# Mixture attention in a fused transformer block: scores over a band of 94 relative positions, and output products per token tile

### What does this kernel compute?

```python
h = concatenate([tok(x), txt], axis=1)
h = h + attn(layernorm(h))
h = h + ffn_block(layernorm(h))          # x = res + _moa(ln1(h)); x + _moe_ffn(ln2(x))

def _moa(x, gate_w, q_w, q_b, k_w, k_b, v_w, v_b, o_w, o_b, rel_table):
    gates = _topk_gates(x @ gate_w, 2)                       # [b, q, e], 8 experts
    q = (einsum('bsd,edh->bseh', x, q_w) + q_b) * HD ** -0.5
    k = x @ k_w + k_b
    v = x @ v_w + v_b
    scores = einsum('bqeh,bkh->beqk', q, k)
    rel_s = einsum('bqeh,rh->beqr', q, rel_table)            # 129 relative positions
    rel_idx = clip(pos[None, :] - pos[:, None], -64, 64) + 64
    scores = scores + take_along_axis(rel_s, rel_idx[None, None], axis=-1)
    p = softmax(scores, axis=-1)
    ctx = einsum('beqk,bkh->bqeh', p, v)
    out = einsum('bqeh,ehd,bqe->bqd', ctx, o_w, gates)
    return out + einsum('bqe,ed->bqd', gates, o_b)
```

### Which lines change?

The queries are ordered position first, expert second, so that a tile of 14 positions x 8 experts has 112 rows; six tiles start at the positions 0, 27, 54, 13, 40, 67 of a sequence (neighbours overlap by one position). A tile needs only the 94 relative positions that its 14 positions can reach with 81 keys. One product now gives 94 columns of keys (81 used) and a band of 94 relative scores, 188 columns together. The keys of the four sequences and the relative table share one tile, which the product reads as two pieces. The band is written to memory and read back as before. The order of the stage changes on all engines: expert units stand between the scores, the patch embedding of the next group is split, the second normalisation is later, and the output product of a token tile follows as soon as its sequences are ready; the context products of the last two sequences share a bank.

```diff
-KW = T + RW                                   # 81 + 161
+QW = 14
+Q0 = [27 * i + 13 * h for h in range(2) for i in range(3)]
+NW = T + QW - 1
+KW = 2 * NW                                   # 2 * 94
 PT = 108
+P2 = EA * QW                                  # 112
-FILL_LN, FILL_S2 = 7, 4
+FILL_PROJ, FILL_LN = 2, 6
...
-        krel = sb("krel", [128, NB, KW])
+        krel = sb("krel", [128, GT + RW])
...
 sync: rel_back(b)
-                    for e, q, tile, row, rows in PIECES:
-                        skewed = bass.AP(tensor=rel_dram, offset=(b * EA * T + e * T + q) * RW + T - 1 - q,
-                                         ap=[[RW - 1, rows], [EA // 2 * T * RW, 2], [1, T]])
+                    for i in range(NP):
+                        skewed = bass.AP(tensor=rel_dram, offset=(b * NP + i) * P2 * NW + QW - 1,
+                                         ap=[[EA * NW - 1, QW], [NW, EA], [1, T]])
...
-                        sp.wait_ge(g1T_act.sem, g1T_act.at(g, 1))
+                        sp.wait_ge(gates1_dve.sem, gates1_dve.at(g, 1))
...
 tensor: before the projection
-                fill(1)
+                fill(FILL_PROJ)
...
 tensor: s2_scores(b)
-                        if n < 3:
-                            pe.wait_ge(qe_act.sem, qe_act.at(g, EA - 2 + n))
+                        if n == 0:
+                            pe.wait_ge(qe_act.sem, qe_act.at(g, EA))
...
-                            last = mm(pa[n % 4][0:PT, i * KW:(i + 1) * KW],
-                                      qeT[:, b, (2 * j + i) * PT:(2 * j + i + 1) * PT], krel[:, b, :],
+                            q0 = Q0[2 * j + i]
+                            keys, offsets = krel[:, b * T:b * T + NW], GT + T - QW - q0
+                            both = bass.AP(tensor=keys.tensor, offset=keys.offset,
+                                           ap=[keys.ap[0], [offsets - b * T, 2], [1, NW]])
+                            last = mm(pa[n % 4][0:P2, i * KW:(i + 1) * KW],
+                                      qeT[:, b, q0 * EA:(q0 + QW) * EA], both,
...
 tensor: the stage's order
+                fill(1)
                 for b in range(NB):
...
                     s2_scores(b)
+                    if 0 < b < NB - 1:
+                        fill(1)
                 if do_next:
-                    patches(g + 1)
+                    patches(g + 1, (0,))
...
-                fill(FILL_S2)
-                for b in range(NB):
-                    fill(1)
+                for b in range(2):
                     p2_transposes(b)
                     fill(1)
-                    ctx_product(b)
+                    ctx_product(b, 0)
+                    ctx_product(b, 1)
+                    fill(1)
+                moa_output(0)
+                p2_transposes(2)
+                fill(1)
+                ctx_product(2, 0)
+                half()
+                ctx_product(2, 1)
+                half()
+                p2_transposes(3)
+                moa_output(1)
+                ctx_product(3, 0)
+                half()
+                ctx_product(3, 1)
+                half()
                 if do_next:
                     embeddings(g + 1)
-                moa_output(0)
+                fill(1)
                 if do_next:
                     token_major(g + 1)
-                moa_output(1)
                 moa_output(2)
...
 scalar: the queries' copy, and the order of the copies
-                    A_(qeT[:, :, e * T:(e + 1) * T], pa[(e + 3) % 4][:, 0:GT].rearrange("p (b t) -> p b t", b=NB),
+                    A_(qeT[:].rearrange("p b (t e) -> p b t e", e=EA)[:, :, :, e], pa[(e + 3) % 4][:, 0:GT].rearrange("p (b t) -> p b t", b=NB),
...
-                for b in range(NB):
-                    if b == 0:
-                        p2_out(b)
-                    if b < NB - 1:
-                        s2_soft(b + 1)
+                for b in range(2):
+                    p2_out(b)
                     fill(1)
-                    if b:
-                        p2_out(b)
+                    s2_soft(b + 1)
+                    ctx_out(b, 0)
+                    ctx_out(b, 1)
                     fill(1)
-                    ctx_out(b)
+                s2_soft(3)
+                p2_out(2)
...
 vector: during the gates, where only the copy of the first scores was
+                def once_and_scores():
+                    if do_b:
+                        dve.wait_ge(out_free.sem, out_free.at(gb, 16))
+                    normalise_once(h_res, src)
+                    fill(1)
+                    s2_out(0)
```

More of the change, by code:

```diff
@@ L51 @@
 BIG = 1e30
-FIRST_STEPS, BODY_STEPS = 2, 38
+FIRST_STEPS, BODY_STEPS = 2, 37
 GATES_AT = 2
-FILL_LN, FILL_S2 = 7, 4
-PIECES = [(e, q, (e * T + q) // PT, (e * T + q) % PT, min(T - q, PT - (e * T + q) % PT))
-          for e in range(EA // 2) for q in range(T) if q == 0 or (e * T + q) % PT == 0]
+FILL_PROJ, FILL_LN = 2, 6
 RING, DIRECT = 3, 2
@@ L162, in build @@
         relb = scores_room[:].rearrange("p (b i t) -> p b i t", b=NB, i=NP)
[L163 to L167, removed]
+        gate_pairs = sb("gate_pairs", [P2, NB, NP])
+        s2max = sb("s2max", [P2, NB, NP])
+        s1max = s2max[0:PT].rearrange("p (s c) i -> p s c i", s=2)
+        s2fac = sb("s2fac", [P2, NB, NP])
+        p2T = p1T[:, 0:NP * P2]
         ctxT = sb("ctxT", [128, EA, GT])
@@ L238, in build @@
         rel_out = [signal(f"rel_out{b}", 16) for b in range(NB)]
-        relb_in = [signal(f"relb_in{b}", 16 * len(PIECES)) for b in range(NB)]
+        relb_in = [signal(f"relb_in{b}", 16 * NP) for b in range(NB)]
         gates_out = signal("gates_out", 16)
-        gates_in = signal("gates_in", 16)
+        gates_in = signal("gates_in", 32)
         out_free = signal("out_free", 16)
@@ L433, in body @@
                         sp.wait_ge(gates_out.sem, gates_out.at(g, 16))
-                        sp.dma_start(gate_rows[:, :], bass.AP(tensor=gate_dram, offset=0,
-                                                              ap=[[PT, NB * NP], [1, PT]])).then_inc(gates_in.sem, 16)
+                        for h in range(2):
+                            rows = slice(3 * NB * h, 3 * NB * (h + 1))
+                            sp.dma_start(gate_rows[rows, :], bass.AP(tensor=gate_dram, offset=Q0[3 * h] * EA,
+                                                                 ap=[[T // 3 * EA, 3 * NB], [1, P2]])).then_inc(gates_in.sem, 16)
+                    if 0 < b < NB - 1:
+                        fill(1)
                 rel_back(NB - 1)
-                fill(FILL_S2 + 2 * NB)
+                fill(7)
                 if do_next:
@@ L465, in transpose_tiles, with patches @@
                     yield last
-            def patches(g):
+            def patches(g, chunks=range(DC)):
                 pe.wait_ge(x_in.sem, x_in.at(g, 16))
-                for m in range(DC):
+                for m in chunks:
                     for c in range(PC):
@@ L744, in p2_transposes, with ctx_product, moa_output @@
                         for j in range(NP // 2):
-                            last = nc.tensor.transpose(pa[i][0:T, j * PT:(j + 1) * PT], sr[:, b, NP // 2 * i + j, 0:T],
-                                                       ident[0:PT, 0:PT])
+                            last = nc.tensor.transpose(pa[i][0:T, j * P2:(j + 1) * P2], sr[:, b, NP // 2 * i + j, 0:T],
+                                                       ident[0:P2, 0:P2])
                         last.then_inc(p2T_ps.sem, 1)
-                def ctx_product(b):
-                    for i in range(2):
-                        pe.wait_ge(p2T_act.sem, p2T_act.at(g, 2 * b + i + 1))
-                        if b:
-                            pe.wait_ge(ctx_act.sem, ctx_act.at(g, 2 * (b - 1) + i + 1))
-                        mm(pa[2 + i][:, 0:4 * T], v2[:, b, :], p2T[:, 4 * i * T:4 * (i + 1) * T],
-                           start=True, stop=True).then_inc(ctx_ps.sem, 1)
+                def ctx_product(b, i):
+                    pe.wait_ge(p2T_act.sem, p2T_act.at(g, 2 * b + i + 1))
+                    if b == 1:
+                        pe.wait_ge(ctx_act.sem, ctx_act.at(g, i + 1))
+                    elif b >= 2:
+                        pe.wait_ge(ctx_act.sem, ctx_act.at(g, 2 * b + i))
+                    mm(pa[2 + i if b < 2 else 3][:, 0:3 * P2], v2[:, b, :], p2T[:, 3 * i * P2:3 * (i + 1) * P2],
+                       start=True, stop=True).then_inc(ctx_ps.sem, 1)
+                def moa_output(t):
+                    pe.wait_ge(ctx_act.sem, ctx_act.at(g, 2 * (t + 2) if t < 2 else 2 * NB))
+                    dst = pa[2 + t // 2][0:TT, (t % 2) * D:(t % 2 + 1) * D]
+                    for e in range(EA):
+                        mm(dst, ctxT[:, e, t * TT:(t + 1) * TT], moa_ow[:, e, :], start=(e == 0), stop=False)
+                    last = mm(dst, gates1T[:, t * TT:(t + 1) * TT], moa_ob[:, :], start=False, stop=True)
+                    if t:
+                        last.then_inc(moa_ps.sem, 1)
```

(127 more changed lines are left out.)

76 lines of the change are left out of this document (27 added, 49 removed).

### What did one profiled run look like?

One profiled execution on the slowest core, in us unless ns is written; L12 is line 12 of the kernel. 1 busy time (PEld: TensorE's weight loads), 2 busy tenths in 40 slices (PEclk: granted clock), 3 DMA queues, 4 the chain that ended last, 5 costly groups with the idle time before them and its releaser, 6 DMA issues.

```text
span 2005.7 us, 40625 instructions
## 1 busy us (share of the span) xinstructions
PE 1869.5 (93%) x15072; PEld 1542.9 (77%) x15072; DVE 1175.1 (59%) x3027; ACT 779.7 (39%) x1697; POOL 344.0 (17%) x342
## 2 busy tenths in 40 slices
PE   6688999999999999999999999999999999999987
PEld 5566878778787877878788787887878787787867
DVE  3637566475656747565574646647565674756544
ACT  2234343344433344344344333434433344434322
POOL 1112021121202112121121202112120211212110
PEclk8579999999999999999999999999999999999988
DMA  3321312323131222312223131232313123230222
GB/s 102 94 72 48 104 32 71 82 80 92 48 95 45 74 82 76 91 44 79 62 80 84 49 102 37 74 82 80 92 46 93 49 74 82 76 95 29 78 51 60
DMA packets 154126, 144.74 MB, mean 72 GB/s; under 512 B 70753, under 2 KB 141802, under 8 KB 149866
## 3 DMA queue, kind: packets, MB, share of 16 engines
q1 hardware_dynamic: 152042, 136.84, 25.2%
q10 hardware_dynamic: 1920, 5.31, 0.8%
HBM read 109.60 MB, written 32.51 MB: 71 GB/s over the span
## 4 chain that ended last, share of the span: by engine, by line
PE 53%; issue 21%; DVE 11%; DMA 4%; POOL 4%; ACT 3%; SPq 2%; DVEq 0%; POOLq 0%; ACTq 0%
PE pa L718 7%; PE pa L734 6%; PE pa L619 4%; PE pa L632 3%; PE pa L519 3%; PE pa L678 2%; PE pa L645 2%; PE p_up L543 2%; SPq L410 2%; PE pa L472 2%; PE pa L507 2%; PE p_acc L557 2%; DMA rel_scratch<-sr 2%; PE p_up L544 2%; PE p_up L545 2%
## 5 line engine op out<-in xcount | busy, mean ns | idle before, releaser
L906 ACT ACTIVATE hid_hi<-gated 128x324 fp32r<-128x324 f32 x256 | 120.3, 470 | 214.9 <-PE p_acc L560 136.3
L557 PE MATMUL p_acc<-hid_hi,w_hi 128*128 128x324 f32 x512 | 193.2, 377 | 4.5 <-DVE hid_lo L1230 3.5
L1104 POOL TENSOR_TENSOR scores_room<-scores_room,s2max 108x486 f32<-108x486 f32 x128 | 128.3, 1002 | 328.9 <-DVE s2max L1319 328.9
L1230 DVE SCALAR_TENSOR_TENSOR hid_lo<-gated,hid_hi 128x324 fp32r<-128x324 f32 x256 | 174.2, 680 | 14.8 <-ACT hid_hi L906 14.8
L793 PE MATMUL pa<-turns,ctxT 128*108 128x256 f32 x768 | 175.2, 381 | 0.5 <-ACT ctxT L1009 0.5
L543 PE MATMUL p_up<-xn_hi,w_hi 128*128 128x324 f32 x512 | 174.4, 341 | 0.0
L1262 DVE SCALAR_TENSOR_TENSOR gated<-p_up,ff_b,gate 128x324 f32<-128x324 f32 x256 | 140.7, 550 | 53.2 <-PE p_up L545 38.8
L734 PE MATMUL pa<-krel,qeT 128*108 128x242 f32 x768 | 163.5, 369 | 0.0
L1370 DVE COPY sr<-pa 108x484 f32<-108x484 f32 x64 | 42.3, 661 | 206.4 <-PE pa L734 206.4
L544 PE MATMUL p_up<-xn_hi,w_lo 128*128 128x324 f32 x512 | 161.4, 315 | 0.0
L545 PE MATMUL p_up<-xn_lo,w_hi 128*128 128x324 f32 x512 | 160.3, 313 | 0.0
(11 more groups left out here) (170 smaller groups left out, 3843.0 us busy)
## 6 DMA issues: line engine op xcount, KB each, us to landing
gate<-gate_scratch SPq DMA_DIRECT2D x224, 162.0 KB, 3.4
rel_scratch<-sr SPq DMA_DIRECT2D x64, 407.5 KB
turns<-moa_qw_in SPq DMA_DIRECT2D x16, 1024.0 KB, 6.8
turns<-moa_ow_in SPq DMA_DIRECT2D x16, 1024.0 KB, 4.9
xT<-x_in SPq DMA_DIRECT2D x16, 588.0 KB, 5.1
turns<-alibi_in SPq DMA_DIRECT2D x16, 410.1 KB
scores_room<-rel_scratch SPq DMA_DIRECT2D x128, 51.3 KB
out<-src ACTq DMA_DIRECT2D x16, 324.0 KB
```

The costliest lines, as they stand in the source:

```text
L557: mm(p_acc[m][:, 0:GT], w2_hi[:, e, cols], hid_hi[:, e % 2, :], start=(e == 0), stop=False)
L1104: nc.gpsimd.tensor_tensor(s1[:, b % 2, c], s1[:, b % 2, c], s1max[:, b % 2, c].unsqueeze(2).broadcast_to((PT, NP, T)), ALU.subtract).then_ ...
L1230: V.scalar_tensor_tensor(hid_lo[:, e % 2, :], gated[:, e % 2, :], 0.0, hid_hi[:, e % 2, :].bitcast(F32), ALU.max, ALU.subtract).then_inc(h ...
```

### How fast was the old version?

| What | Value |
|---|---|
| Median time | 2001.57 us |
| The profiled execution's own time | 2007.51 us |
| Its span in the profile | 2005.7 us |
| Mean granted TensorE clock | 0.965 |
| TensorE matmuls busy | 1869.5 us (93%) |
| TensorE weight loads busy (beside the matmuls) | 1542.9 us (77%) |
| VectorE, ScalarE, GpSimd busy | 1175.1, 779.7, 344.0 us |
| Transposes of the attention weights (L745), all groups | 50.0 us |
| Context products (L754), all groups | 89.5 us |
| Bytes moved by DMA | 144.74 MB |

### What happened to the run time?

Run time went up by 2.5%.

The kernel became slower: 2053.93 us (median of four runs, 2052.9 to 2056.45) against 2002.84 us before on the same chip, a ratio of 1.0246 (95% interval 1.0228 to 1.0265). The forecast was 1964 us.

A forecast was written before the change was run, and what follows sets the result against it. TensorE, busy 93% of the span, was taken as the bound; -2.3 + 0.3 + 0.7 - 2.0 + 0.8 = -2.5 us a group, -40 us in all, rounded down to -38, gave 1964 us, between 1942 and 1990.

The forecast's parts named there:

- the wait for the attention weights: TensorE's wait, ahead of the transposes, for the softmax to make the weights ready; the forecast's sum had no term for it.
- the strongest way to slower: First batch's softmax chain keeps its 18 us, TensorE arrives after 15: 3 us a group, about 2012 us; slower had chance 0.08.
- TensorE's own work and its old waits: Whole kernel: TensorE, busy 93% of the span, bounds it, so its work per group and its waits count.
- TensorE's own work falls by 1.3 us a group: TensorE per group of four sequences: scores -2.3, wider tiles +0.3 and more expert pieces +0.7 us.
- scores -2.3: 24 score products of a group shrink from 242 to 188 columns, from 10.2 to 7.9 us: -2.3 us.
- wider tiles +0.3: Tiles of 112 instead of 108 rows widen weight transposes and context products by 3.7%: 0.3 us more a group.
- more expert pieces +0.7: Expert blocks cut into about four more pieces, whose first matmuls and returns cost time: some 0.7 us a group.
- The old waits: Context products' 31.7 us for ScalarE's copies and projection's 11.0 us for normalised heads: new order returns 2 us a group.
- Sharing one bank: Last batches' two context products share a bank, each pair waiting for a copy: +0.8 us a group.

### Why was the prediction wrong?

The main cause of the loss is the pace at which SyncE's queue issues the reads of the relative scores. The change keeps 24 reads a group, but gives them a shape of 14 x 8 rows in memory against 112 rows in the tile. An issue of that shape takes 0.79 us, where the issues of the kernel before took 0.35 us (medians). A sequence's scores therefore come back every 5.0 to 5.6 us, the softmax of the second sequence is late, and TensorE waits 92.6 us for attention weights where it waited 4.3 us. Two comparisons carry this. With the same reads issued as plain rows, without the skew (0.43 us an issue), the changed kernel took 1988.6 us instead of 2053.9, against 2006.1 before, and the wait fell to 43.0 us. With eight reads a sequence at 0.79 us it took 2119.3 us, and with those same eight, their rows sent to adjacent partitions so that the issue fell to 0.39 us, 2018.7 us. Over all six forms of the read that were run with the new order, from 10.2 to 25.2 us of queue time a group, the kernel's time rises with the queue time, from 1988.6 to 2119.3 us. Slowing the queue of the old kernel with one small load behind each read took it from 2005.6 to 2135.6 us, but by an estimate from one group about half of this came by another path: in nearly every group VectorE waited some 4.9 us for an expert's gate row, loaded by the same queue. At the transposes TensorE waited only 21.5 us there.

The step that failed: the sum put the wait for the attention weights at nothing. The forecast had named that wait as the strongest way to slower (weights ready 18 us after the scores began, TensorE there after about 15, 3 us a group, 2012 us), and set it aside because the band is smaller and the first read leaves earlier. Both were so: the first read left 6.3 us after the scores began instead of 7.1. But the forecast never priced the issue of the reads, and six issues took 5.96 us instead of 2.92. The first sequence's weights took 18.4 us, and TensorE was there after about 16.9, so it waited 1.7 us, less than the 3 us feared. The second sequence, which the forecast did not follow, cost more: its weights were ready after 26.5 us instead of 23.5, TensorE was there after 22.3, and it waited 4.2 us, with some 1.7 us of lowered clock behind it by estimate. Of the 92.6 us, 67.1 stand ahead of the second sequence.

The other steps of the forecast, one by one:

- That TensorE's own work and its old waits set the time: right for most of the loop, but not for the stretch from the scores to the second sequence's transposes, where TensorE waits for the chain of copy, write, read, sum and softmax.
- TensorE's own work falls by 1.3 us a group, 21 us in all (scores -2.3, wider tiles +0.3, more expert pieces +0.7): about right in sum, since its busy time fell by 16.0 us, and by 31.2 us with plain rows. The scores went from 10.2 to 8.3 us a group instead of 7.9.
- Wider tiles cost 0.3 us a group and four more expert pieces 0.7 us: both look too low. With plain rows, where the clock was 0.967 as against 0.965 before, the busy time of the transposes and the context products rose by 17.7 us, 1.1 us a group, and that of the first matmul of each expert block by 14.7 us (the experts' first products) and 7.7 us (their second), 1.4 us a group. Such times overlap with their neighbours', so not all of it is time lost.
- The old waits give 2 us a group back: right. The context products no longer wait for the copied weights (31.7 us before, 0.2 after), the projection went from 11.0 to 2.1 us, together 2.5 us a group. Two waits that the forecast did not name shrank too, by 20.4 us: that of the mixture gates' product (12.2 to 0.8 us) and that of a transposition of normalised tokens (11.4 to 2.4 us).
- Sharing one bank costs 0.8 us a group: less, 6.6 us in all, about 0.4 a group.
- Not foreseen: an expert unit that now stands right ahead of the gates' transposition uses the bank that the transposition needs, and TensorE waits 0.8 us a group until VectorE has read it (12.0 us in all); the gate rows' read queues behind the six slow ones (9.1 us of wait, 0.8 us with plain rows); and TensorE's waits for VectorE within the expert units grew from 3.5 to 11.4 us.

What is left even with plain rows: 1988.6 us is still 25 us above the forecast, and 43.0 us of waits for the weights remain. In the group followed, the second sequence's weights were then ready 22.9 us after the scores began, no later than before (23.5), but TensorE was there after 20.5 us and waited 2.45 us; before, it came when they were just ready. So what remains comes from TensorE being there earlier. How much of that is the new order and how much the shorter products was not isolated by a run of its own.

The Trainium skill, "DMA: Bandwidth & Descriptors", section "Issuing engines are not separate DMA queues", calls the time to initiate a DMA "usually small relative to the DMA itself". Here the measurement says otherwise: one issue takes 0.79 us, half of the 1.5 us that pass from the end of the last issue to the start of the sum, and 24 of them fill 19 us of a queue in each group.

The shape that makes an issue slow is not fully known. Quick were a read with the same sizes on both sides that lands on adjacent partitions (81 x 2 x 81 and its shorter pieces, 0.35 us; 14 x 6 x 81, 0.39 us) and plain rows (0.43 us). Slow were 14 x 8, 8 x 14 and 16 x 7 rows against 112 (0.79, 0.655, 0.60 us), and a read with equal sizes that lands on every eighth partition (0.79 us). A quick read that also brings each row its own scores was not tried in the new layout.

### What carries over to other kernels?

A transfer has a price on the queue that issues it, apart from its bytes, and the trace shows it as the duration of the issuing instruction: when a change alters the shape of a read that many wait for, multiply that duration by the number of issues between the first and the last consumer, and look what else stands behind them on the same queue. Before counting work taken off the busiest engine, follow every round of a pipelined chain, not the first alone, and compare when its result is ready with when the busy engine will arrive. Fewer bytes and fewer columns did not make this stage faster while the pace of issues set it.

### What did the runs show of the hardware that was not expected?

- The issue of a read of the relative scores took from 0.35 to 0.79 us, by its shape and the partitions it lands on; sending the same rows to adjacent partitions instead of every eighth halved it (0.789 to 0.392 us).
- After TensorE stood idle for 4.20 us its granted clock was 0.57 over the next 4.00 us and 1.00 again in the 3.80 us behind. At the lower of its two levels, 1.2 instead of 2.4 GHz, expert matmuls started 0.27 us apart instead of 0.15.
- ScalarE's copy of the queries (128 x 324) went from 0.53 to 0.85 us when its results were written 32 bytes apart instead of side by side. It still fits inside TensorE's 1.1 us for the next queries; TensorE's matmuls waited 0.9 us for it in the whole run.
